# Routing steps cut into single instructions and placed by a tally of VectorE's work; an early tile's gathers moved ahead of its two accumulations

### What does this kernel compute?

```python
# x: (16, 512, 256)
x = x + attention(layernorm(x))        # 16 heads of 16; two corner scores set to -1e9; softmax; Wo
y = layernorm(x)
scores = (y @ router_w.T + router_b) / max(temperature, 0.1)      # 8 experts
for _ in range(3):                                                # within each sequence
    scores -= logsumexp(scores, axis=experts)
    scores -= logsumexp(scores, axis=tokens)
gates = exp(scores); gates /= sum(gates, experts) + 1e-8
vals, idx = top_k(gates, 2); w = vals / (sum(vals) + 1e-8)
all_out = (relu(y @ wg[e]) * (y @ wp[e])) @ wo[e]                 # 256 -> 512 -> 256, for each expert e
out = x + y + sum(w * all_out[idx])    # for the two chosen experts of each token
```

### What does the change do?

The VectorE steps are cut into single instructions or short runs; `link` only counts, and the wait (`linked`) stands at the head of the next step and within the runs. Two VectorE steps in a row are one unit apart. A step is put off while a tally of VectorE's work says that it would be more than 0.75 us behind. A TensorE step now wants a bank free for three units. In the early tiles the gather of tile i+3 moves to piece 4, the two accumulations stand together at piece 8, and the second no longer waits for the first. From batch 16 on, scatters go out in every unit instead of in every second one.

```diff
-    ("pe", "ranks", 0), ("dve", "positions", 0)]
-TABLE_STEPS = [("dve", "table", 0), ("pe", "table_rows", 0)]
+ROUND = (("dve", "less_col"), ("dve", "row_max"), ("dve", "less_row"), ("act", "row_exp"), ("dve", "row_sum"),
+         ("act", "row_log"), ("dve", "less_log"), ("dve", "part_max"), ("pe", "col_turn"), ("pe", "col_spread"),
+         ("act", "col_exp"), ("pe", "col_sums"))
+ROUTE_STEPS = [(eng, name, it) for it in range(ITERS) for eng, name in ROUND[0 if it else 1:]] + [
+    ("act", "col_inv", 0), ("dve", "inverse", 0), ("dve", "balance", 0), ("act", "gates", 0),
+    ("dve", "gate_sum", 0), ("dve", "gate_share", 0)] + [
+    ("dve", name, c) for c in range(2) for name in ("less_top", "top", "match", "rank_match", "pick", "select")[0 if c else 1:]] + [
+    ("dve", "chosen", 0), ("pe", "ranks", 0), ("dve", "top_sum", 0), ("dve", "entry_gates", 0), ("dve", "prepare", 0),
+    ("dve", "counted", 0), ("dve", "scan", 0), ("dve", "slots", 0), ("dve", "next_slots", 0),
+    ("dve", "at_slots", 0), ("dve", "positions", 0), ("dve", "indices", 0)]
+TABLE_STEPS = [("dve", "held", 0), ("dve", "tiles", 0), ("dve", "bases", 0), ("dve", "experts", 0), ("dve", "rows", 0),
+               ("pe", "table_rows", 0)]
 ROUTE_EVACS = {"col_turn": "dve", "col_spread": "dve", "col_sums": "act", "ranks": "dve", "table_rows": "dve"}
 
 
@@ -97,25 +102,75 @@
 def bank_free(u):
 
 
-    b, at = divmod(u, UNITS_A_BATCH)
-    return sum(placed(b, who, places)[0] <= at <= placed(b, who, places)[-1] and present(b, who)
-               for _, _, _, who, places in MISC) < 2
+    def held(v):
+        b, at = divmod(v, UNITS_A_BATCH)
+        return sum(placed(c, who, places)[0] + UNITS_A_BATCH * (c - b) <= at
+                   <= placed(c, who, places)[-1] + 1 + UNITS_A_BATCH * (c - b) and present(c, who)
+                   for _, _, _, who, places in MISC for c in (b - 1, b, b + 1))
+    return all(held(v) < 2 for v in range(u, u + 3))
+
+
+DVE_UNIT, DVE_ROUTE, DVE_LATE = 1.11, 0.35, 0.75
+
+
+def dve_work():
+
+
+    work = [0.0] * (UNITS_A_BATCH * (BODIES + 2))
+    for b in range(BATCHES + 2):
+        at = UNITS_A_BATCH * b
+        for _, _, evac, who, places in MISC:
+            if evac == "dve" and present(b, who):
+                work[at + placed(b, who, places)[-1] + 1] += 0.62
+        if present(b, "cur"):
+            for s in range(UNITS_A_BATCH):
+                work[at + s] += 0.62
+        for who, some in (("prev", (3, 6, 10, 19, 22, 36, 39, 43)), ("cur", (51, 54))):
+            for s in some:
+                if present(b, who):
+                    work[at + s] += 0.62
+        for who, some in (("next", {5: 0.7, 7: 0.7, 9: 0.4, 18: 0.7, 21: 0.7}), ("prev", {59: 0.7, 63: 0.7}),
+                          ("routed", {0: 0.4, 2: 1.6})):
+            for s, us in some.items():
+                if present(b, who):
+                    work[at + s] += us
+    return work
 
 
 def route_places():
 
+
+    work = dve_work()
+
+    def late(u):
+
+        behind = 0.0
+        for v in range(max(0, u - 24), u + 1):
+            behind = max(0.0, behind + work[v] - DVE_UNIT)
+        return behind
 
     at = {"dve": {}, "act": {}, "pe": {}, "pool": {}}
     free = 0
     for n, (first, count, gap) in enumerate(ROUTE_GROUPS):
         u = max(UNITS_A_BATCH * (first + count + 1) + 13 + (LATE if n == LAST_GROUP else 0), free)
+        before = "dve"
         for eng, name, it in ROUTE_STEPS + (TABLE_STEPS if n >= EARLY_GROUP else []):
-            while eng == "pe" and not bank_free(u):
-                u += 1
+            u += 1 if eng == before == "dve" else gap + (1 if before == "pe" else 0)
+            if name in ("top_sum", "col_inv"):
+                u -= gap - 1
+            if eng == "pe":
+                while not bank_free(u):
+                    u += 1
+                if ROUTE_EVACS[name] == "dve":
+                    work[u + 1] += DVE_ROUTE
+            if eng == "dve":
+                while late(u) + max(0.0, work[u] + DVE_ROUTE - DVE_UNIT) > DVE_LATE:
+                    u += 1
+                work[u] += DVE_ROUTE
             at[eng].setdefault(u, []).append((n, name, it))
-            u += gap + (1 if eng == "pe" else 0)
-            if name == "positions":
+            if name == "indices":
                 at["pool"][u] = [(n, "scatter", 0)]
+            before = eng
         free = u + 1
     return at
 
...
                 ins.then_inc(route_chain, 1)
-                dve.wait_ge(route_chain, links[0])
+
+            def linked():
+
+                wait(dve, route_chain, links[0])
...
+            def table(n, name):
+
+                phase = n - EARLY_GROUP
+                start = (regoff, start_of)[phase]
+                if name == "held":
+                    link(nc.vector.scalar_tensor_tensor(out=held[:, :], in0=next_slot[:, :],
+                                                        scalar=(-float(TILE - 1), 0.0)[phase], in1=start[:, :],
+                                                        op0=ALU.add, op1=ALU.subtract))
+                    linked()
+                    link(tt(reached_tile[:, :, :], held[:, :].unsqueeze(2).broadcast_to([P, NE, MOST]),
+                            steps_of[:, :].unsqueeze(1).broadcast_to([P, NE, MOST]), ALU.is_gt))
+                elif name == "tiles":
+                    link(red(tiles_of[:, :], reached_tile[:, :, :], AX_X, ALU.add))
+                    linked()
+                    link(nc.vector.tensor_tensor_scan(tiles_to[:, :], ones[:, 0:NE], tiles_of[:, :], 0.0,
+                                                      ALU.mult, ALU.add))
+                elif name == "bases":
+
+                    link(tt(held[:, :], tiles_of[:, :], tiles_to[:, :], ALU.subtract))
+                    link(ts(base_of[:, NE:NE + 1], tiles_to[:, NE - 1:NE], -float(TILE), float(NE * REGION),
+                            ALU.mult, ALU.add))
+                    link(ts(over[:, :], tiles_to[:, :], tile_no[:, phase:phase + 1], None, ALU.is_le))
+                    linked()
+                    link(nc.vector.scalar_tensor_tensor(out=base_of[:, 0:NE], in0=held[:, :], scalar=float(TILE),
+                                                        in1=start[:, :], op0=ALU.mult, op1=ALU.add))
+                    if phase == 0:
+
+                        linked()
+                        link(ts(held[:, :], held[:, :], float(EARLY), 0.0, ALU.add, ALU.max))
+                elif name == "experts":
+                    link(red(tile_col[:, 0:1], over[:, :], AX_X, ALU.add))
+                    link(tt(base_gap[:, :], base_of[:, 1:NE + 1], base_of[:, 0:NE], ALU.subtract))
+                    if phase == 0:
+                        link(tt(held[:, :], held[:, :], tiles_of[:, :], ALU.min))
+                    linked()
+                    link(ts(tile_col[:, 0:1], tile_col[:, 0:1], float(NE - 1), None, ALU.min))
+                    link(tt(over[:, :], over[:, :], base_gap[:, :], ALU.mult))
+                    if phase == 0:
+                        link(nc.vector.scalar_tensor_tensor(out=start_of[:, :], in0=held[:, :], scalar=float(TILE),
+                                                            in1=regoff[:, :], op0=ALU.mult, op1=ALU.add))
+                elif name == "rows":
+                    link(red(tile_col[:, 1:2], over[:, :], AX_X, ALU.add))
+                    linked()
+                    link(tt(tile_col[:, 1:2], tile_col[:, 1:2], tile_at[:, phase:phase + 1], ALU.add))
+                    linked()
+                    tt(tile_col[:, 1:2], tile_col[:, 1:2], base_of[:, 0:1], ALU.add).then_inc(tile_col_set, 1)
+
             def route(n, name, it):
                 first, count, nt, half = group_of(n)
                 done = n * ITERS + it + 1
                 s_ = sc[:, half, 0:nt, :]
                 red1, gates1, match1 = row_red[:, 0:nt], gates[:, 0:nt, :], match[:, 0:nt, :]
-                if name == "row_max":
+                total, inverse, log = col_sum[:, 0, 0:count, :], col_sum[:, 1, 0:count, :], col_log[:, 0:count, :]
+                size = NE * (nt + 1)
+                counted = counts[:, 0:size].rearrange("p (e t) -> p e t", e=NE)
+                reached = before[:, 0:size].rearrange("p (e t) -> p e t", e=NE)
+                flags = chain[:, 0:size].rearrange("p (e t) -> p e t", e=NE)
+                chosen2 = sel[:, :, 0:nt, :]
+                linked()
+                if name == "less_col":
...
                     link(tt(gates1, gates1, along(red1, nt), ALU.mult))
+                elif name == "less_top":
+                    link(nc.vector.scalar_tensor_tensor(out=gates1, in0=sel[:, 0, 0:nt, :], scalar=-4.0,
+                                                        in1=gates1, op0=ALU.mult, op1=ALU.add))
                 elif name == "top":
-                    c = it
-                    if c:
-                        link(nc.vector.scalar_tensor_tensor(out=gates1, in0=sel[:, 0, 0:nt, :], scalar=-4.0,
```

(108 more changed lines are left out.)

### Where does the old version spend its time?

The page is one execution under the profiler, slowest core; times in us unless marked ns, Lnnn a source line. Parts: engine busy times, 40 slices in busy tenths (PEclk is TensorE's granted clock), DMA queues, the critical chain, the costliest instruction groups (busy, mean ns, idle before and its releaser), DMA issues.

```text
span 2052.9 us, 29756 instructions
## 1 busy us (share of the span) xinstructions
PE 1910.1 (93%) x9758; PEld 1180.6 (58%) x9759; DVE 1123.9 (55%) x2216; ACT 854.0 (42%) x1576; POOL 815.6 (40%) x962
## 2 busy tenths in 40 slices
PE   5899999999899999999988989999789999999996
PEld 2334444444344444444433348888667888888885
DVE  5688877878887788787897742223111111111111
ACT  2566666656566565566655551111111111111110
POOL 2122322232444232364225524445465444555442
PEclk8999999999999999999999999999999999999998
DMA  3412222221222222222121246455555555665552
GB/s 87 74 55 94 78 77 80 94 71 63 86 77 74 77 77 74 68 79 86 64 76 53 74 133 166 125 149 127 92 123 124 131 148 152 157 154 149 137 147 29
DMA packets 197482, 204.26 MB, mean 99 GB/s; under 512 B 49960, under 2 KB 156448, under 8 KB 197344
## 3 DMA queue, kind: packets, MB, share of 16 engines
q1 hardware_dynamic: 165184, 164.74, 25.7%
q0 software_dynamic: 31360, 37.38, 11.1%
q10 hardware_dynamic: 800, 0.39, 0.1%
HBM read 115.37 MB, written 35.82 MB: 74 GB/s over the span
## 4 chain that ended last, share of the span: by engine, by line
PE 63%; DMA 14%; DVE 9%; issue 6%; ACT 4%; POOL 3%; SPq 0%; ACTq 0%; POOLq 0%; DVEq 0%
PE s L439 17%; PE s L599 14%; PE misc L439 13%; DMA out<-prob,meta 13%; PE pv L439 9%; PE pv L612 7%; DVE mx L1175 4%; ACT prob L829 1%; PE s L589 1%; POOL slots_scratch L1385 1%; ACT qk L762 1%; DVE xn L949 1%; PE misc L489 1%; DVE stats L939 1%; POOL rstd L1337 1%
## 5 line engine op out<-in xcount | busy, mean ns | idle before, releaser
L1175 DVE TENSOR_REDUCE mx<-s 128x1 f32<-128x512 f32 x1024 | 674.5, 681 | 215.0 <-PE s L439 207.3
L829 ACT ACTIVATE prob<-s 128x512 f32<-128x512 f32 x1024 | 593.9, 598 | 453.6 <-PE s L439 451.5
L439 PE MATMUL s<-stacks 101*128 101x512 bf16 (+1 forms) x2048 | 602.1, 387 | 52.4 <-DVE mx L1175 23.5
L599 PE MATMUL s<-xin,wup 128*128 128x256 f32 x2272 | 505.6, 379 | 0.0
L599 PEld LDWEIGHTS s<-xin,wup 128*128 128x128 f32 x2272 | 430.7, 190 | 59.7 <-issue 1.5
L1422 POOL DMA_INDIRECT out<-prob,meta x142 | 225.7, 1590 | 383.7 <-DMA out<-prob,meta 181.7
L439 PEld LDWEIGHTS s<-stacks 101*128 101x128 bf16 (+1 forms) x2048 | 185.8, 100 | 324.5 <-DVE mx L1175 108.5
L861 ACT ACTIVATE xc<-s 128x512 f32<-128x512 f32 x142 | 84.8, 597 | 535.3 <-PE s L599 535.3
L1183 DVE TENSOR_TENSOR qk<-xc,s 128x512 f32<-128x512 f32 x142 | 97.6, 688 | 365.2 <-PE s L599 365.2
L439 PE MATMUL pv<-prob,vau 128*32 128x512 f32 x2048 | 275.0, 609 | 10.0 <-ACT prob L829 8.6
L612 PE MATMUL pv<-wos,qk 128*128 x1136 | 261.5, 383 | 0.9 <-DVE qk L1183 0.9
(11 more groups left out here) (174 smaller groups left out, 1364.8 us busy)
## 6 DMA issues: line engine op xcount, KB each, us to landing
stacks<-parts SPq DMA_DIRECT2D x762, 64.0 KB
wup<-in_L_ffn_wg SPq DMA_DIRECT2D x71, 512.0 KB, 4.3
wup<-in_L_ffn_wp SPq DMA_DIRECT2D x71, 512.0 KB, 5.4
xin<-in_L_attn_x SPq DMA_DIRECT2D x16, 512.0 KB, 4.1
xres<-in_L_attn_x SPq DMA_DIRECT2D x16, 512.0 KB, 4.0
xn_scratch<-xn SPq DMA_DIRECT2D x16, 512.0 KB
out<-xres SPq DMA_DIRECT2D x16, 512.0 KB, 4.3
wos<-in_L_ffn_wo SPq DMA_DIRECT2D x16, 256.0 KB, 2.7
```

The source lines that it names most:

```text
L439: return nc.tensor.matmul(o, l, r, start=start, stop=stop)
L599: last = nc.tensor.matmul(o[half][:, part * TILE:(part + 1) * TILE], wup[:, r % RING, which, k, (2 * half + part) * P:(2 * half + part + 1 ...
L829: nc.scalar.activation(prob[:, t % 2, u % GH, :], s2[:, u % 2, :], ACT.Exp).then_inc(exp_done, 1)
L1175: nc.vector.tensor_reduce(mx[:, g % 2, s % TT, s // TT:s // TT + 1], s1[:, s1_bank(g * STEP + s), :], AX_X, ALU.max)\
```

### How long did it take before?

| what | value |
|---|---|
| time, median of 3 runs | 2044.73 us (2041.78 to 2046.27) |
| profiled execution: time, span | 2054.6 us, 2052.9 us |
| busy: PE, DVE, ACT, POOL | 93%, 55%, 42%, 40% |
| PE busy, from 100, 200, 300 us | 97.16, 97.07, 97.97 |
| PE busy, from 400, 500, 600, 700 us | 94.38, 92.19, 95.67, 94.29 |
| PE busy, from 800, 900, 1000, 1100 us | 91.79, 94.87, 86.97, 94.45 |
| PE busy, from 1200, 1300, 1400, 1500 us | 96.37, 100.00, 85.92, 89.29 |
| PE busy, from 1600, 1700, 1800 us | 98.20, 99.20, 100.00 |
| row maxima (DVE, 1024 times) | 674.5 us, 681 ns each |
| accumulations (POOL, 142 times) | 225.7 us busy, 383.7 us idle before them |

### What was expected?

The prediction took TensorE, busy 93% of the span, to bound the kernel. From 2044.7 us it took 15 us for attention and 24 us for the early tiles, giving 2005.7, stated as 2006 us, range 1992 to 2026.

### What happened to the run time?

The kernel now needs 2.5% less time.

| | before | changed |
|---|---|---|
| time, median | 2045.5 us (2041.78 to 2051.74, 4 runs) | 1990.17 us (1989.35 to 1997.12, 4 runs) |
| ratio to before | | 0.9748 (95%: 0.9728 to 0.9767) |
| span of the profiled execution | 2052.9 us | 1989.1 us |
| first tile scaled, last tile scaled | 1236.08, 2037.56 | 1208.57, 1974.12 |
| from the first to the last scaled tile | 801.48 us | 765.55 us |

The kernel is 2.5% faster. "Scaled" is VectorE's multiplication of a tile's result by its gates, once in each of the 71 tiles; the traces give its start. Of the 63.4 us between the last scaled tiles of the two profiled executions 27.5 us were there at the first tile, and 35.9 us came in the tiles. The profiled execution of before lies 9 us above its median (2054.6 us), so the traces show somewhat more than the 55 us between the medians.

A forecast was written before the change was run, and what follows sets the result against it.

The forecast's parts named there:

- TensorE bounds, and only its gaps can be won: Whole kernel: TensorE is busy 93% of the span, so only its gaps in attention and early tiles can be won.
- Early tiles, 24 us: Expert tiles, 1350 to 1650 us: 23 of 26.3 us of waits for gathered rows won, plus 1 us of clock.
- 1 us for the clock: Early expert tiles: 1 us gained from the clock that dips beside the longest gap.
- The tiles after about 1660 us show no such gap: Later expert tiles: they keep their old order and have no gap from late gathers; no gain counted.
- The chain behind the late gathers: Early tiles: an accumulation waits 10.99 us for another's landing, is issued at 1464.31, and gathers stand behind it.
- The two accumulations not waiting for each other, and the gathers ahead: Early tiles: with both, GpSimd issues about 10.3 us a tile against TensorE's 10.8, and gathers leave earlier.
- Attention, 15 us: 400 to 1200 us: shorter VectorE routing runs win 15 us, a little under half of about 35 us lacking.
- some maxima will still come late: Attention: VectorE's instructions stay, 77 to 84% busy, so the gain is a little under half of 35 us.
- The links: Attention routing on VectorE: pauses for a link now come mostly before the next step; no separate size.
- The strongest way to the other side: Third group's scatters finish after attention, first tiles wait, gathers stay late: about 2053 us; chance of slower 0.04.

The follow-up runs named there:

- the tiles' part alone: Kernel before with only the early tiles changed: gathers ahead, two accumulations together, the second not waiting; routing as before. 2014.53 us, ratio 0.9847.

### Why was the prediction right about the direction and the places, and too small in both terms?

The forecast was 2006 us, from 2044.7 less 15 us for attention and 24 us for the early tiles, with a range of 1992 to 2026. The kernel took 1990.17 us (median) at a ratio of 0.9748. That is just below the low end of the range; the ratio taken on the time from which the forecast started gives 2044.73 x 0.9748 = 1993.2 us.

**The main cause.** Two engines that feed TensorE had work in one piece that was longer than TensorE's slack. One is GpSimd, with its round: all that it issues for one expert tile, and the waits between. The other is VectorE, with its routing instructions. With the tiles' part alone in the kernel before, it took 2014.53 us: 31.4 us come from GpSimd's round in the early tiles, which went from 14.0 us to 10.36 us and so under TensorE's 10.80 us a tile. With the routing steps cut beside that part (and thereby spread over more units, with the scatters denser, but without the bank rule and the tally), it took 1991.37 us: the other 23 to 24 us come from breaking up VectorE's routing bursts, behind which TensorE had stood for up to 4.7 us at a time.

**TensorE bounds, and only its gaps can be won: right.** It went from 93% to 95% busy, and from 1200 to 1900 us it is busy without a gap.

**Early tiles, 24 us: right mechanism, term too small.** The forecast had GpSimd's round at about 10.3 us against 10.8 us a tile; 10.36 and 10.80 were measured. The mis-sized term is the gain: the count took the 26.3 us of recorded waits for gathered rows, less a discount, and 1 us for the clock. The run with this part alone gained 31.4 us, and between the traces the tiles took 35.9 us less. In the 127 us from 1443 us of the trace before, TensorE idled 127 - 103.70 = 23.3 us, and its 472 matmuls took some 6 us more than 469 took after the change (103.70 us against 97.00), at a granted clock of 0.96 instead of 1.00; together that is the 29.3 us by which nine tiles got shorter. So the clock, put at 1 us, was the term most out. The rest lies in tiles 28 to 35 and 41 to 46, 6.7 us in all, which ran up to 2 us over 10.80 us each before; 5.5 us of it came back with the wait between the two accumulations alone dropped. "The tiles after about 1660 us show no such gap" was wrong by 1.9 us.

**The chain behind the late gathers: read in part backwards at its longest wait.** The forecast took 10.99 us of GpSimd's waiting, from 1453 to 1464.31 us, for the landing of an accumulation that held up the gathers. The tile to be accumulated next was scaled only at 1462.28 us, so most of that wait followed from TensorE's gap. The gap itself came from gathers already issued at 1442.41 and 1443.71 us, the second of which took 11.7 us to land (median 4.7). The rounds after it, of 14.0 us, are the chain as forecast.

**"The two accumulations not waiting for each other, and the gathers ahead": both were needed, which the forecast did not say.** With the second accumulation of the changed kernel waiting again, the kernel took 2041.12 us and the round 14.9 us, longer than the 14.0 us before the change. With that wait alone taken away in the old order, it gained 0.4%, and the round stayed 13.6 us. What counts is where a landing of some 5 us after the issue is filled by other issues. The order of before filled it after the first accumulation (two gathers, two scatters) and had one scatter behind the second; the new order needs to fill it once and has 6.5 us of issues for it. The Trainium skill, page "DMA: Bandwidth & Descriptors", section "Rules for kernel authors", says that an accumulating DMA must not overlap another access of the same bytes; here the two halves of a tile hold different tokens of one expert, and tiles still wait for each other, so the overlap is allowed. No run here shows what an overlap on the same bytes does.

**Attention, 15 us: right place, wrong wait, term too small.** The forecast saw a lack of 35 us of busy time and discounted it by more than half since "some maxima will still come late". Maxima do: TensorE waited 16.1 us for them before and 14.4 us after, between 400 and 1200 us, and 14.2 us in another execution of the old attention code. But they were not the bulk. 19.4 us of waits went at the two banks that TensorE's smaller jobs share (the misc banks), which VectorE or ScalarE had emptied late, and with them matmuls at a lowered clock behind the longest ones: over the same 4100 matmuls idle time fell by 19.7 us and busy time by 8.3 us. Between traces the gain was 27.5 us at the first tile, by times about 24 us. Keeping the bursts and only giving TensorE's routing steps a bank free for three units gave 13 to 14 us (2031.76 us): late banks are about half of it, and two waits of 4.5 us for a maximum and one of 4.1 us for the table stayed. Cutting the bursts without the bank rule and without the tally gave all of it (1991.37 us). So in the changed kernel the bank rule, and the placing by the tally, add nothing: without the rule the changed kernel took 1986.0 us, without the tally 1991.43 us.

**The links: no pause worth having.** The forecast named VectorE's pauses for links, the waits of a small instruction for the one before; in the trace of before linked instructions follow each other within 0.03 to 0.05 us (1088.23 plus 0.17 us, then 1088.43), well under 1 us over a burst of eighteen. The Trainium skill, page "VectorE: DVE Perf Modes", section "The DRAIN you can't avoid", says that a semaphore after each of a run of operations costs nothing extra; the trace agrees but for those gaps. No run moved the link waits alone. It is the length of the run, 4.1 us, that held TensorE.

**The strongest way to the other side did not come, but a trace of it did.** The forecast feared that the third group's longer list of routing steps would end after attention, with the first tiles waiting for its scatters. Its table is copied 31.8 us later (1124.36 us) and its last scatter issued at 1172.35 us, 15 us before attention's last matmuls; SyncE waits 10.6 us for these scatters before it loads for the first tiles, and TensorE then waits 2.7 us once for their weights. Neither wait is there in the two kernels that put no step off by the tally of VectorE's work, so they go with the putting off of steps. The denser scatters were not tried apart; the kernel with the tiles' part alone, which lacks them, has the same 765.5 us of tiles, so they add nothing there.

### What carries over to other kernels?

Compare the longest run of one engine's work that TensorE must wait behind with TensorE's slack there: eighteen small instructions of 0.2 us or so in a row cost 4.7 us and some half-speed matmuls, while the same eighteen, in five steps of two to six, left three waits of at most 0.43 us. For an engine that issues transfers, add up its round: issues plus each wait for a landing that no other issue fills, and hold that against the tile time of the bounding engine; put the transfers that may overlap side by side, and all else behind them. When sizing what idle time is worth, add what the clock loses after it.

### What did the runs show of the hardware that was not expected?

- An accumulation into memory through an index landed in 3.9 us (median; 3.6 to 10.3 us in the changed kernel, up to 13.0 us in the one where the second waits). The Trainium skill, page "DMA: Bandwidth & Descriptors", section "Anatomy of one DMA — SWDGE (gpsimd) path", puts a transfer from GpSimd at 2.0 us plus its bytes at 436 GB/s, which would be an estimate of 2.3 us for 128 KB; the accumulation's measured time decides, and it is longer.
- After an idle stretch of 4.68 us TensorE's next eight value matmuls took 1.94 us instead of 1.06 us, the lower of its two clock levels, 1.2 GHz; the granted clock was 0.50 from 1090 to 1095 us. Shorter gaps did not all act alike: after one of 2.85 us in the early tiles of the kernel before, sixteen matmuls took the usual 3.62 us, while after one of 2.16 us at the end of attention in the changed kernel eight value matmuls took 1.86 us instead of 1.06.
- The same attention code reached the tiles 5 to 6 us apart in different profiled executions (1236.08 and 1231.06 us; 1208.57 and 1202.62 us), so differences of that size between single traces say nothing.
